# Block attention over pixel patches: x and out laid out by unit and column half, a new order on TensorE, stores issued from GpSimd's queue

### What is the reference?

```python
# x [4, 64, 504, 504] float32; w_ptg [48, 64], b_ptg [48]; w_out [64, 16], b_out [64]
y = einsum('oc,bchw->bohw', w_ptg, x) + b_ptg          # 48 = 3 kinds (q, k, g) x 16 channels
y = pad(y, H and W from 504 to 512)
# a token is a patch of 8x8 pixels x 16 channels (1024 values of each kind);
# a block is 4x4 tokens, and attention runs inside a block
sa = softmax(q @ k.T, axis=2)                          # [blocks, 16, 16]
o  = sa @ g                                            # [blocks, 16, 1024], back to pixels
out = einsum('oc,bchw->bohw', w_out, o) + b_out + x    # cropped to 504 x 504
```

### What was edited?

The host lays x and out so that each strip holds first its left, then its right unit, each in two column halves of a patch (columns 0 to 3, then 4 to 7), and in each part every partition's values lie together: 8,192 bytes in a left unit's part, 7,936 in a right unit's. A load or store moves one such part, about 1 MB. `X` has 8 slots of one unit (the same room as 4 strips). The six projections of a unit are now three for each column half, and read contiguous x. `QKG` and `OF` are laid by column, with the tokens adjacent. SyncE issues the loads alone; GpSimd's queue issues the stores, each when its half is added. On TensorE the second half of a unit's output projection comes after the next unit's turn of P, and the other steps are put in a new order; ScalarE and VectorE follow it. For the last unit TensorE also runs 15 matmuls on constant data in three places, and its first output half goes to the banks of the mix.

```diff
-        X = sb("X", [128, SLOTS, SIDE, ROWS, WIDTH])
-        QKG = sb("QKG", [128, KINDS, PATCH, PADCOLS, SIDE])
+        X = sb("X", [128, SLOTS, PATCH * ROWS * TOK])
+        QKG = sb("QKG", [128, KINDS, GROUPS, PATCH, TOK])
...
-        OF = sb("OF", [128, GROUPS, SIDE, GCOLS * PATCH])
+        OF = sb("OF", [128, GROUPS, PATCH, TOK])
...
+        def out_bank(u, h):
+            return MIX_BANK if (u, h) == (UNITS - 1, 0) else OUT_BANK
...
+        def dram_part(t, u, h):
+            n, g = divmod(u, GROUPS)
+            first = 128 * (g * HALVES * part_size(0) + h * part_size(u))
+            return t[n, first:first + 128 * part_size(u)].rearrange("(p f) -> p f", p=128)
+        def slot_part(u, h):
+            return X[:, u % SLOTS, h * part_size(u):(h + 1) * part_size(u)]
+        def slot_rows(u, h, r, count):
+            return slot_part(u, h)[:, r * row_size(u):(r + count) * row_size(u)]
...
+            load(0, 0)
+            sp.dma_start(par[:, first], params[:, first]).then_inc(w_loaded, 16)
+            load(0, 1)
+            sp.dma_start(par[:, rest], params[:, rest]).then_inc(rest_loaded, 16)
+            for u in range(1, SLOTS):
+                for h in range(HALVES):
+                    load(u, h)
+            for u in range(SLOTS, UNITS):
+                for h in range(HALVES):
+                    sp.wait_ge(out_stored[u % SLOTS][h], times(u - SLOTS))
...
+            def store(u, h):
+                nc.gpsimd.dma_start(dram_part(out, u, h), slot_part(u, h)).then_inc(out_stored[u % SLOTS][h], 16)
+            for u in range(UNITS):
+                for h in range(HALVES):
+                    pool.wait_ge(out_kept, kept_before(u, h + 1))
+                    store(u, h)
+            for u in range(UNITS - SLOTS, UNITS):
+                for h in range(HALVES):
+                    pool.wait_ge(out_stored[u % SLOTS][h], times(u))
...
+            keep(1, 0, 3)
             for u in range(UNITS):
                 keep_pt(u)
                 if u + 1 < UNITS:
-                    keep(u + 1, 2, PARTS)
+                    keep(u + 1, 3, PARTS)
+                if u + 2 < UNITS:
+                    keep(u + 2, 0, 1)
+                if u + 1 < UNITS:
                     exponential(u + 1)
                 if u + 2 < UNITS:
-                    keep(u + 2, 0, 2)
+                    keep(u + 2, 1, 3)
...
-                nc.vector.transpose(OF[:, u % GROUPS, :, :].rearrange("p s (q t r) -> p q r t s", q=TILES, r=PATCH),
-                                    PS[:, MIX_BANK:MIX_BANK + 2, :].rearrange("p b (q r f) -> p (b q) r f", q=2, f=TILE)
+                nc.vector.transpose(OF[:, u % GROUPS, :, :].rearrange("p c (q t) -> p q c t", q=TILES),
+                                    PS[:, MIX_BANK:MIX_BANK + 2, :].rearrange("p b (q c f) -> p (b q) c f", q=2, f=TILE)
                                     ).then_inc(o_turned, 1)
...
+            def add_x(u, h, pair):
+                dve.wait_ge(out_made, HALVES * u + h + 1)
+                place = slot_rows(u, h, 2 * pair, 2).rearrange("p (r f) -> p r f", r=2)
+                bank = out_bank(u, h) + 2 * pair
+                nc.vector.scalar_tensor_tensor(out=place, in0=PS[:, bank:bank + 2, 0:row_size(u)],
+                                               scalar=bias[:, OUT_BIAS:OUT_BIAS + 1], in1=place,
                                                op0=ALU.add, op1=ALU.add).then_inc(out_kept, 1)
             dve.wait_ge(w_loaded, 16)
@@ -321,59 +293,47 @@
             add_halves(0)
             norm(0)
             for u in range(UNITS):
-                more = u + 1 < UNITS
+                if 0 < u < UNITS - 1:
+                    add_x(u - 1, 1, 0)
+                    add_x(u - 1, 1, 1)
+                if u == UNITS - 1:
+                    add_x(u - 1, 1, 0)
                 turn_o(u)
-                add_x(u, 0)
-                if more:
+                if u + 1 < UNITS:
+                    turn_g(u + 1)
                     mask_scores(u + 1)
                     maximum(u + 1)
-                add_x(u, 1)
-                if more:
                     add_halves(u + 1)
                     norm(u + 1)
-                    turn_g(u + 1)
-                add_x(u, 2)
-                add_x(u, 3)
+                if u == UNITS - 1:
+                    add_x(u - 1, 1, 1)
+                add_x(u, 0, 0)
+                add_x(u, 0, 1)
+            add_x(UNITS - 1, 1, 0)
+            add_x(UNITS - 1, 1, 1)
...
+                        pe.wait_ge(x_loaded[u % SLOTS][h], times(u))
+                    if u:
+                        pe.wait_ge(qkg_kept, PARTS * u + j - 1)
+                    for r in range(ROWS):
+                        mm = nc.tensor.matmul(PS[quarter(r), proj_bank(u, j), 0:row_size(u)], W[:, kind, :],
+                                              slot_rows(u, h, r, 1), start=True, stop=True)
+                    mm.then_inc(projected, 1)
...
+            def project_out(u, h):
                 g = u % GROUPS
                 pe.wait_ge(o_turned, u + 1)
-                if u or b:
-                    pe.wait_ge(out_kept, kept_before(u, 2 * b))
+                if (u, h) == (UNITS - 1, 1):
+                    pe.wait_ge(out_kept, kept_before(u, 0))
+                elif (u or h) and out_bank(u, h) == OUT_BANK:
+                    pe.wait_ge(out_kept, kept_before(u, h))
                 for r in range(ROWS):
-                    made = PS[:, OUT_BANK + r, 0:2 * width(g)].rearrange("p (s w) -> p s w", s=2)
-                    mm = nc.tensor.matmul(made, WO[quarter(r), :], OF[quarter(r), g, 2 * b:2 * b + 2, 0:width(g)],
+                    mm = nc.tensor.matmul(PS[:, out_bank(u, h) + r, 0:row_size(u)], WO[quarter(r), :],
+                                          OF[quarter(r), g, PARTCOLS * h:PARTCOLS * (h + 1), 0:ntoks[g]],
                                           start=True, stop=True)
                 mm.then_inc(out_made, 1)
-            project_first()
-            pe.wait_ge(pads_made, 1 + KINDS)
-            project(1, 0, 1)
+            project(0, 0, PARTS)
             score(0)
-            project(1, 1, 2)
             pe.wait_ge(rest_loaded, 16)
+            project(1, 0, 3)
             for u in range(UNITS):
+                last = u == UNITS - 1
+                if last:
+                    keep_warm(END_WARM_UPS)
                 turn_p(u)
-                if u + 1 < UNITS:
-                    project(u + 1, 2, 4)
+                if not last:
+                    project(u + 1, 3, 5)
+                if u:
+                    project_out(u - 1, 1)
+                if last:
+                    keep_warm(END_WARM_UPS)
                 mix(u)
-                if u + 1 < UNITS:
-                    project(u + 1, 4, PARTS)
+                if not last:
+                    project(u + 1, 5, PARTS)
+                if u + 2 < UNITS:
+                    project(u + 2, 0, 1)
+                if not last:
+                    score(u + 1)
+                else:
+                    keep_warm(END_WARM_UPS)
                 project_out(u, 0)
-                if u + 1 < UNITS:
-                    score(u + 1)
                 if u + 2 < UNITS:
-                    project(u + 2, 0, 2)
-                project_out(u, 1)
+                    project(u + 2, 1, 3)
+            project_out(UNITS - 1, 1)
...
+def pixels_by_unit(x, t_range):
+    strips, rest = x.shape[1] // STRIP, x.shape[2] // PATCH
+    pixels = x.reshape(x.shape[0], strips, SIDE, HALVES, PATCH // HALVES, rest, HALVES, PATCH // HALVES)
+    return pixels[:, :, :, :, :, t_range].transpose(1, 6, 0, 3, 4, 7, 5, 2)
```

More of the change, by code:

```diff
@@ L21, in block_attention_kernel @@
     AX = mybir.AxisListType
-    CH, HEIGHT, WIDTH = x.shape
+    CH = 128 // HALVES
+    STRIPS, STRIP_SIZE = x.shape
     ROWS = PATCH // HALVES
[L25 to L32, removed]
     GROUPS = 2
-    GCOLS = PADCOLS // GROUPS
-    TOK = SIDE * GCOLS
+    UNITS = GROUPS * STRIPS
+    SLOTS = 8
+    TILE = 32
+    TOK = 128
     NEAR = TOK // 2
-    TILE = 32
     TILES = TOK // TILE
-    RUN = ROWS * WIDTH
-    UNITS = GROUPS * STRIPS
-    BATCHES = SIDE // 2
+    PARTCOLS = PATCH // HALVES
     Q, K, G = range(KINDS)
[L43 to L47, removed]
+    assert HALVES * CH == 128 and ROWS * HALVES * C1 == 128 and HALVES * C1 == TILE
+    ntoks = (TOK, STRIP_SIZE // (128 * ROWS * PATCH) - TOK)
     ctx = ExitStack()
@@ L86, in block_attention_kernel @@
         PARTS = len(PROJECTIONS)
[L87 removed]
+        SCORE_BANK, PT_BANK, MIX_BANK, PROJ_BANK, OUT_BANK, WARM_BANK = 0, 1, 0, 2, 4, 3
         def proj_bank(u, j):
             return PROJ_BANK + (j if u == 0 else j % 2)
[L93 to L94 removed]
+        def out_bank(u, h):
+            return MIX_BANK if (u, h) == (UNITS - 1, 0) else OUT_BANK
+        x_loaded = [[sem(f"x_loaded_{s}_{h}") for h in range(HALVES)] for s in range(SLOTS)]
+        out_stored = [[sem(f"out_stored_{s}_{h}") for h in range(HALVES)] for s in range(SLOTS)]
```

(105 more changed lines are left out.)

21 lines of the change are left out of this document (9 added, 12 removed).

### Where does the old version spend its time?

One profiled execution on the slowest core, in us unless ns is written; L12 is line 12 of the kernel. 1 busy time (PEld: TensorE's weight loads), 2 busy tenths in 40 slices (PEclk: granted clock), 3 DMA queues, 4 the chain that ended last, 5 costly groups with the idle time before them and its releaser, 6 DMA issues.

```text
span 224.8 us, 4657 instructions; the slowest of 8 cores (223.0 to 224.8 us)
## 1 busy us (share of the span) xinstructions
PE 185.4 (83%) x1736; PEld 77.3 (34%) x1736; DVE 142.2 (63%) x176; ACT 94.9 (42%) x200; POOL 1.8 (1%) x10
## 2 busy tenths in 40 slices
PE   6467896898989999898989898989898997956530
PEld 1223332424333334343434334243333443423200
DVE  0003383485968777677778694949687776777352
ACT  2064533254453535444537272635535365541000
POOL 3000000000000000000000000000000000000000
PEclk9999997999999999999999999999999999996755
DMA  3999999999999999999999999999999932976355
GB/s 120 218 290 301 291 334 342 339 342 339 418 283 263 343 343 329 320 330 320 327 334 327 319 322 327 330 327 317 340 346 412 340 138 83 375 283 238 135 180 182
DMA packets 16821, 66.57 MB, mean 296 GB/s; under 512 B 1312, under 2 KB 9632, under 8 KB 16800
## 3 DMA queue, kind: packets, MB, share of 16 engines
q1 hardware_dynamic: 16800, 66.28, 88.6%
HBM read 33.25 MB, written 33.03 MB: 295 GB/s over the span
## 4 chain that ended last, share of the span: by engine, by line
PE 43%; DVE 31%; DMA 9%; issue 7%; SPq 6%; DVEq 1%; ACT 0%; ACTq 0%
PE PS L413 16%; DVE X L312 15%; DVE OF L301 14%; PE PS L400 14%; PE PS L354 11%; DMA X<-x 9%; SPq L166 3%; PE PS L392 2%; DVE S L271 1%; SPq L169 1%; SPq L188 1%; DVEq L50 1%; DVE negmax L276 0%; ACT PT L243 0%; SPq L185 0%
## 5 line engine op out<-in xcount | busy, mean ns | idle before, releaser
L354 PE MATMUL PS<-X,par 128*32 128x496 f32 (+2 forms) x816 | 92.5, 570 | 7.5 <-DMA X<-x 5.7
L312 DVE SCALAR_TENSOR_TENSOR X<-PS,par,X 128x1024 f32<-128x1024 f32 (+1 forms) x64 | 78.8, 1252 | 26.4 <-PE PS L413 26.4
L238 ACT ACTIVATE QKG<-PS,par 128x512 f32<-128x512 f32 (+1 forms) x90 | 63.9, 724 | 45.0 <-PE PS L354 42.8
L413 PE MATMUL PS<-OF,par 32*128 32x512 f32 (+1 forms) x256 | 37.4, 650 | 21.0 <-DVE OF L301 12.4
L301 DVE STREAM_TRANSPOSE OF<-PS 128x1024 f32<-128x1024 f32 x16 | 34.1, 2130 | 29.4 <-PE PS L400 29.4
L354 PEld LDWEIGHTS PS<-X,par 128*32 128x32 f32 x816 | 22.0, 109 | 44.9 <-issue 41.2
L400 PE MATMUL PS<-GT,PT 128*128 128x256 f32 x128 | 34.6, 416 | 1.4 <-ACT PT L243 1.4
L296 DVE STREAM_TRANSPOSE GT<-QKG 128x1024 f32<-128x1024 f32 x16 | 19.8, 1238 | 17.8 <-DMA par<-params 17.8
L400 PEld LDWEIGHTS PS<-GT,PT 128*128 128x128 f32 x128 | 24.7, 204 | 17.9 <-issue 14.8
L413 PEld LDWEIGHTS PS<-OF,par 32*128 32x128 f32 x256 | 11.2, 186 | 47.7 <-issue 47.7
L243 ACT ACTIVATE PT<-PS 32x128 f32<-32x128 f32 x64 | 17.2, 269 | 17.5 <-PE PS L392 16.3
(11 more groups left out here) (14 smaller groups left out, 13.1 us busy)
## 6 DMA issues: line engine op xcount, KB each, us to landing
X<-x SPq DMA_DIRECT2D x28, 1008.0 KB, 22.1
out<-X SPq DMA_DIRECT2D x28, 1008.0 KB, 16.9
X<-x SPq DMA_DIRECT2D x4, 512.0 KB, 8.1
out<-X SPq DMA_DIRECT2D x4, 512.0 KB, 3.6
X<-x SPq DMA_DIRECT2D x4, 496.0 KB, 10.0
out<-X SPq DMA_DIRECT2D x4, 496.0 KB, 3.6
par<-params SPq DMA_DIRECT2D x1, 160.0 KB, 9.8
par<-params SPq DMA_DIRECT2D x1, 51.5 KB, 4.8
```

Source lines behind the costliest of these rows:

```text
L238: nc.scalar.activation(kept, rows, ACT.Identity, bias=bias[:, kind:kind + 1]).then_inc(qkg_kept, 1)
L312: nc.vector.scalar_tensor_tensor(out=place, in0=made, scalar=bias[:, OUT_BIAS:OUT_BIAS + 1], in1=place, op0=ALU.add, op1=ALU.add).then_inc ...
L354: mm = nc.tensor.matmul(made, W[:, PROJECTIONS[j][1], :], X[:, n % SLOTS, sides.start:sides.stop, r, columns(g)], start=True, stop=True)
L413: mm = nc.tensor.matmul(made, WO[quarter(r), :], OF[quarter(r), g, 2 * b:2 * b + 2, 0:width(g)], start=True, stop=True)
```

### What were the times without the change?

| What | Value |
|---|---|
| time, median of 3 runs | 226.38 us (225.54 to 228.56) |
| the profiled execution's own time | 226.46 us |
| its span, slowest core | 224.8 us |
| spans of the eight cores | 223.0 to 224.8 us |
| TensorE busy, mean granted clock of this core | 185.4 us (83%), 0.953 |
| VectorE, ScalarE busy | 142.2 us (63%), 94.9 us (42%) |
| DMA | 66.57 MB, mean 296 GB/s; the SyncE queue takes 88.6% of 16 engines' span |
| DMA packets | 16821, of them 9632 under 2 KB |
| VectorE transpose L301 (to `OF`), 16 times | 34.1 us, 2130 ns each |
| VectorE transpose L296 (to `GT`), 16 times | 19.8 us, 1238 ns each |
| first L301, last L301 | start at 25.30 us, at 210.00 us |

### What was expected?

The prediction took DMA to limit nearly the whole kernel: 66.3 MB at 328 GB/s, 202 us, plus 2 us before and about 4 us after, 208 us, above TensorE's 202 us. It forecast 209 us, range 202 to 218.

### Faster or slower?

New time over old: 0.946, so faster.

The changed kernel takes 214.82 us (median, 214.24 to 215.58), the kernel before 227.14 us beside it: a ratio of 0.946, 95% interval 0.939 to 0.954. It is faster by 5.4%. The profiled execution spans 212.6 us on its slowest core, 12.2 us less than before. Ratios leave out runs that stood over 1.5% above the fastest of their kernel or had one die at a lower clock; medians keep them.

A forecast was written before the change was run, and what follows sets the result against it.

The forecast's parts named there:

- sum by TensorE: Whole kernel: first L301 transpose near 22 us, fifteen units 167 us, then the tail; some 202 us.
- sum by transfers: Whole kernel: 66.3 MB at 328 GB/s is 202 us, plus 2 us before and about 4 us after; 208 us.
- this length no longer ends a wait on TensorE: Transpose at L301: should fall from 2.13 us towards 1.24 us, but TensorE would no longer wait for it.
- moving the second output projection under the softmax and the transpose: TensorE order: previous unit's second output projection fills the wait; 0.9 us idle per unit before.
- 11.0 to 11.2 us a unit in the steady stretch: TensorE's steady pace after the change, for fifteen units; 11.85 us a unit before.
- the larger sum, 208 us by the transfers: Whole kernel: the DMA total exceeds TensorE's 202 us, so DMA limits nearly the whole kernel.
- loads sharing with stores may hold TensorE up a little late in the run: Late in the run: loads share DMA with stores from another queue, delaying TensorE a little; no size given.
- The first transpose: Start of the kernel: the first L301 transpose starts near 22 us, 25.3 before.
- Fifteen units: TensorE's middle stretch: fifteen units at 11.0 to 11.2 us each give 167 us.
- The end: Tail of TensorE's sum: about 15 us before, changed a little by finer overlap; put at about 13 us.
- about 4 us at the end for the last stores: End of the DMA sum: about 4 us added for the last stores.
- The forecast's rival: Pool-queue stores cost transfer rate or delay loads: at 290 GB/s, 235 us; slower by over 2% had chance 0.06.

### Why was the prediction right, and in which steps it was wrong?

The forecast was a faster kernel, 209 us in a range of 202 to 218, with the transfers as the new limit. The measured time is 214.82 us, against 227.14 before. The direction and the range held; the limit it named did not, and three terms of its sum by TensorE and one of its sum by transfers were too small.

**The main cause: the transpose into `OF` became shorter, 1.24 us for 2.13.** Its output now has adjacent tokens, where elements that followed each other had lain 1 KB apart. TensorE had idled 0.92 us per unit for it and for additions of VectorE, and now idles 0.25, so that a unit takes 11.19 us and not 11.93. With the old order of work and the short transpose a unit takes 11.24 us; with the new order and a transpose lengthened by 0.97 us it takes 11.93; with the old order and the long transpose 11.96. In this stretch the length decides and the order doesn't. In whole times the kernel with the long transpose takes 226.17 us in the new order and 226.66 in the old one, where the kernel before took 228.55; the changed kernel took 0.946 of the time before, with the long transpose 0.992. The Trainium skill, "SBUF — State Buffer", section "Door 1: The DMA port swizzle", says that accesses that stay in one 16-byte line run at full bandwidth and each step to a new line pays. By that rule the old output, a new line for each element, is the slow one, and the two lengths, 2.13 and 1.24 us, agree in direction; no run here varied the stride alone, so that the reason why the transpose became shorter is argued and not shown.

**Wrong: that this length no longer ends a wait on TensorE.** The prediction saw the transpose come down to 1.24 us, but gave the steady gain to moving the second output projection under the softmax and the transpose. In the new order the scores stand where the output projection stood: right behind the transpose, with two projections (16 matmuls, 1.83 us) to cover it. The transpose lengthened by 0.97 us cost the new order 7.9 us of waits in eight units, where the kernel before had 7.4.

**Right in size: 11.0 to 11.2 us a unit in the steady stretch.** Measured 11.19. The step before was read as 11.85 us from one pair of transposes; over eight units it was 11.93, and less 0.92 us of idle time it could fall to 11.0 at best. That this bound was nearly reached was right for another reason than the one given: the forecast owed it to the order, and the length of the transpose brought it. In this the number was lucky.

**Wrong: that the larger sum, 208 us by the transfers, decides.** With 15 of the 32 stores left out the kernel took 213.13 us beside 216.53 us with all of them. With 15 of 66 MB less to move it won 3.4 us, so that the transfers don't set the time of the whole kernel. A DMA share of 1.00 showed that the queues had work, as loads ran up to eight units ahead, not that TensorE waited for it. What the prediction named last, that loads sharing with stores may hold TensorE up a little late in the run, is what happened. A unit moves 66.28 MB / 16 = 4.14 MB in 11.19 us, which asks for 370 GB/s. The windows of 30 us from 60 to 150 us show 326 to 330. The lead of the loads shrinks from unit to unit, and in a repeated run of the changed kernel seven of eight cores wait for x, up to 4.1 us. The Trainium skill, "DMA: Bandwidth & Descriptors", section "Specifications", puts the memory limit of one core at about 358 GB/s. Over 30 us the trace agrees; over shorter stretches it doesn't, as from 34 to 41 us this core moved 372 GB/s and all eight cores moved 368 to 386.

**Mis-sized: the terms of the sum by TensorE, 202 us.** The first transpose was put near 22 us; it starts at 26.02 on the slowest core. The parameters, behind 1 MB of x in the queue, came at 8.6 us, and the first projections then ran at half their usual rate up to about 14 us (see the last section). Fifteen units were put at 167 us; they took 171.2. The first of these took 11.70 us, and the last three 11.90, 11.51 and 13.19, beside 11.17 for each of the eleven between. The end was put at about 13 us; it took 15.4. 26.0 + 171.2 + 15.4 is the span of 212.6 us.

**Mis-sized: about 4 us at the end for the last stores.** From the end of the last addition to the end of the span it took 8.0 us, where it had taken 4.0 before, and for 3.6 us of them nothing moved. With the stores issued from SyncE between the loads, the same stretch took 4.3 to 6.5 us on the eight cores.

**The second unit: 3.8 us, as the chain of waits before had told.** Before, a load of x held it. TensorE waited 1.7 us, and the granted clock of the stretch from 34 to 41 us fell to 0.76. With the first loads in 8 KB runs, the first 15 us move 232 GB/s and the next 331, where they had moved 202 and 295, and the wait is gone. With the old order and the lengthened transpose the second unit still took 11.90 us for the 15.46 before, so that this gain comes from neither. No run tells the longer pieces from the new division of the loads.

**The new order is worth 2.8 us side by side, at the end.** It took 216.53 us and the old order with the same layouts 219.35; with the transfers relieved 213.13 and 214.74. With half of the stores left out, the stretch from the start of the last transpose to the end took 14.0 to 14.2 us on the eight cores in the new order and 16.3 to 17.3 in the old. There the new order has matmuls on constant data, other banks for one output half, and no wait between the two projections. On one core two projections took 2.04 us each at a granted clock of 0.50 in the old order and 2.28 us together at 0.90 in the new one, which is 1.8 of the 3.4 us between them up to the last addition; by this estimate the wait between the projections makes the rest. None of these was changed alone.

**The Pool queue is worth nothing that shows, and costs some 3 us at the end.** With the stores issued from SyncE the kernel took 212.61, 212.93, 216.30 and 217.50 us. The forecast's rival was that the Pool queue costs transfer rate or delays the loads. The rate did not fall: the windows from 60 to 150 us show 326 to 330 GB/s, where 120 to 150 us had shown 328 before. Late loads came with either queue. What the rival left out was a longer end. With the Pool queue the span ends 3.5 to 4.3 us after the last byte on the eight cores, with SyncE 0.8 to 1.5 us. The profiled run with SyncE had late loads as well (up to 5.0 us of waits on one core), so that its whole time doesn't show what the end gained.

### What carries over to other kernels?

Before reordering an engine's queue, look at what stands right behind the step it waits for, and how long that step is: here a new order only changed which matmul waited, and a layout that halves the step's cost removed the wait in either order. A DMA share of 1.00 is no proof of a limit where loads run ahead; compare the bytes a unit needs per unit time with the rate, and see how long the lead lasts. When two limits lie within a few per cent, taking away one brings out the other. When stores move to another engine's queue, look at the stretch between the last byte and the end of the span as well as at the transfer rate.

### What did the runs show of the hardware that was not expected?

After the matmuls on constant data TensorE stood idle for 3.51 us, until the parameters had landed. The first 48 matmuls of the projection then took 8.05 us. The timeline of TensorE (start, length, instruction, idle before it):

```profile
8.82 8.05 PE L334 MATMUL PS<-X,par 128*32 128x512 f32 x48 [3.51 <-DMA par<-params]
...
25.84 1.90 PE L334 MATMUL PS<-X,par 128*32 128x496 f32 x16
```

Three times the second row is 5.7 us. The weight loads tell how long the slow part lasted:

```profile
13.06 0.22 PEld L334 LDWEIGHTS PS<-X,par 128*32 128x32 f32 x4 [0.63 <-issue]
13.91 0.23 PEld L334 LDWEIGHTS PS<-X,par 128*32 128x32 f32 x4 [0.63 <-issue]
...
14.96 0.13 PEld L334 LDWEIGHTS PS<-X,par 128*32 128x32 f32 x4 [0.29 <-issue]
15.39 0.13 PEld L334 LDWEIGHTS PS<-X,par 128*32 128x32 f32 x4 [0.29 <-issue]
```

Up to about 14 us four matmuls take 0.85 us, behind that 0.43: half rate, although the windows from 9 to 14.5 us show a granted clock of 1.00. Over this run and a repeated one, fourteen other cores did the same 48 without a break, in 6.68 to 8.27 us, after idle times of 1.95 to 4.01 us; the longer idle time doesn't go with the longer work (4.01 us before 6.68, 2.50 us before 8.27). In the same windows five of these cores show a granted clock of 0.70 to 0.74 and nine show 1.00. The granted clock of a stretch doesn't always show such a slow part; the length of the matmuls does.

From the last byte to the end of the span, in steps of 0.25 us, it took 3.5 to 4.5 us on every core of every run with all 32 stores on the Pool queue, 2.25 to 2.5 us with 17 stores on it, and 0.75 to 1.5 us with the stores on SyncE, in this kernel and in the kernel before. Why the Pool queue ends so late, and whether it goes by the number of stores, wasn't tried.

TensorE's work, its order and the bytes were the same in both runs of the changed kernel, yet on one occasion one core of eight waited for x after 40 us (0.7 us) and on the other seven did (up to 4.1 us), and the medians are 214.82 and 216.53 us. On core 7 the windows of 30 us from 60 to 150 us show 326 to 330 GB/s in the first run and 321 to 328 in the second. In a kernel whose loads only just keep up, so small a change may be what the times show; no run varied it alone.
